# Embedding and decay stages as one, by batches, and the feed-forward weight sizes summed in the scan's group 0

**Trace summary.** How to read it: one execution, slowest core, us unless ns; L and a number is a source line. 1 busy time by engine, 2 the same in 40 slices (tenths; PEclk the granted TensorE clock), 3 DMA queues, 4 the chain that set the end, 5 groups by cost and what they waited for, 6 DMA issues and landing times. The chain is left out here.

```text
span 1627.0 us, 33111 instructions
## 1 busy us (share of the span) xinstructions
PE 1449.0 (89%) x8683; PEld 1049.3 (64%) x8706; DVE 1322.6 (81%) x2761; ACT 1178.8 (72%) x2889; POOL 550.7 (34%) x631
## 2 busy tenths in 40 slices
PE   3567999999999999999999999999999995389997
PEld 1245777776777777777777777777777774144443
DVE  5933698897988978888888888888888885788886
ACT  3642778787778787787887878878778872278886
POOL 5330233333333333333333323333333332145442
PEclk9998999999999999999999999999999997699999
DMA  8612233333333433333343343433434434400000
GB/s 297 224 52 72 98 118 122 123 121 114 111 117 122 121 112 121 116 123 118 117 122 111 120 125 106 128 113 120 123 108 130 123 90 152 190 8 21 26 19 33
DMA packets 103423, 182.62 MB, mean 112 GB/s; under 512 B 18112, under 2 KB 27712, under 8 KB 101504
## 3 DMA queue, kind: packets, MB, share of 16 engines
q1 hardware_dynamic: 102000, 177.06, 34.5%
q0 software_dynamic: 1280, 4.20, 0.8%
HBM read 165.35 MB, written 15.86 MB: 111 GB/s over the span
## 5 line engine op out<-in xcount | busy, mean ns | idle before, releaser
L835 ACT ACTIVATE m_t<-cum_row,cum_col 128x128 f32<-128x128 f32 x768 | 244.2, 391 | 39.5 <-issue 24.9
L727 PE MATMUL p_proj<-x_hi,wi_hi 128*128 128x512 f32 x768 | 238.4, 432 | 27.3 <-DVE conv L977 19.0
L1055 POOL TENSOR_TENSOR g_lo<-gate,g_hi 128x256 fp32r<-128x256 f32 x192 | 148.5, 773 | 224.7 <-issue 175.9
L973 DVE SCALAR_TENSOR_TENSOR conv<-p_proj,half,conv 128x511 f32<-128x511 f32 (+2 forms) x288 | 214.6, 745 | 6.8
L727 PE MATMUL p_proj<-x_lo,wi_hi 128*128 128x512 f32 x768 | 212.8, 399 | 0.0
L727 PE MATMUL p_proj<-x_hi,wi_lo 128*128 128x512 f32 x768 | 211.2, 397 | 0.0
L1049 POOL TENSOR_TENSOR y_acc<-y_acc,sq 128x256 f32<-128x256 f32 x192 | 142.6, 743 | 149.5 <-ACT sq L860 142.0
L727 PEld LDWEIGHTS p_proj<-x_hi,wi_hi 128*128 128x128 f32 x768 | 138.6, 190 | 69.4 <-DVE conv L977 34.1
L1017 DVE TENSOR_TENSOR c_dec<-e_row,c_t 128x512 f32<-128x512 f32 x192 | 137.0, 713 | 52.3 <-DMA e_row<-ecum_scratch 52.0
L1071 POOL TENSOR_TENSOR h_dec<-h_next,e_row 128x256 f32<-128x256 f32 x96 | 86.4, 901 | 257.7 <-DVE h_next L1024 257.7
L727 PEld LDWEIGHTS p_proj<-x_hi,wi_lo 128*128 128x128 f32 x768 | 145.6, 190 | 35.8
(11 more groups left out here) (182 smaller groups left out, 2901.4 us busy)
## 6 DMA issues: line engine op xcount, KB each, us to landing
cum_row<-cum_scratch SPq DMA_DIRECT2D x192, 256.0 KB, 3.2
e_row<-ecum_scratch SPq DMA_DIRECT2D x192, 256.0 KB, 3.4
w_raw<-in_w_ffn SPq DMA_DIRECT2D x12, 1024.0 KB, 8.1
stage<-in_w_in SPq DMA_DIRECT2D x48, 256.0 KB, 3.5
stage<-in_w_ffn SPq DMA_DIRECT2D x48, 256.0 KB, 3.9
stage<-in_w_out SPq DMA_DIRECT2D x24, 256.0 KB, 3.1
tern_scratch<-piece SPq DMA_DIRECT2D x48, 128.0 KB, 1.8
tern<-tern_scratch SPq DMA_DIRECT2D x12, 512.0 KB, 5.8
```

What stands on the lines that cost most here:

```text
L727: last = pe.matmul(out, w[c], x[c], start=(p == 0 and c == 0 and not begun), stop=(p == len(passes) - 1 and c == len(w) - 1 and not more))
L835: ins = act.activation(m_t[:, (s + 1) % 2, h, :], cum_row[:, h, :], ACT.Relu, scale=-1.0, bias=cum_col[:, at, h:h + 1])
L973: dve.scalar_tensor_tensor(out=cv[:, back:], in0=p_proj[j % 2][:, 0:SEQ - back], scalar=half[:, 6 * j + tap:6 * j + tap + 1], in1=cv[:, ba ...
L1055: pool.tensor_tensor(g_lo[:, (s - 1) % 2, :, :], gate[:, :, :], g_hi[:, (s - 1) % 2, :, :], ALU.subtract).then_inc(glo_done, 1)
```

**Timings so far.**

| what | value |
|---|---|
| median of three runs | 1629.43 us (1629.01 to 1630.01) |
| profiled execution: time, span | 1628.78 us, 1627.0 us |
| busy: PE, DVE, ACT, POOL | 1449.0, 1322.6, 1178.8, 550.7 us |
| mean granted TensorE clock | 0.976 of full speed |
| HBM read, written | 165.35 MB, 15.86 MB |

**Computes.**

```
h = W_eff[x]                       # W with 64 rows of deltas added; 2048 tokens of 512
xn = rms(layernorm(h)) * norm_w
z, xc, B, C, dt = split(xn @ in_proj_w.T, ...)         # 3072, 3072, 128, 128, 48 wide
xc = silu(conv4(xc)); dt = softplus(dt + dt_bias); A = -exp(A_log)
state = exp(A*dt) * state + B x xc;  y = C . state + D * xc     # 48 heads, 512 steps, 4 batches
h = h + (layernorm(h)) + (rms(y) * silu(z)) @ out_proj_w.T
s = mean(|w|); wq = round(tanh(w / (s + eps))) * arctanh(s)     # for w1, w2, w3 (1 M values each)
h = h + layernorm(h) + ...         # h passes through a gated feed-forward with wq
```

**Change tried.**

`embed` and `decays` become one block, `front`. The mask of trained rows is made from the gathered ids by 16 transposes, not from a broadcast load. Statistics are taken for tiles 0 to 7 and for 8 to 15; GpSimd multiplies by the norm weights and makes the residual with one operation; the projections of a batch follow its four tiles, and softplus, decay and cumulative sum go by halves. The scratch arrays are stored whole, in 3 DMAs where there were 36. The 12 chunks of weights are loaded into tiles of the output accumulator `acc` that group 0 has not reached yet, and summed by ScalarE in slots -4, -3, -2, -1, 0, 1, 2, 3, 5, 6, 8 and 9 of group 0; group 0 writes the accumulators where it added to zeros before. The logarithm for the weights' scale is taken in `ffn`.

```diff
-def embed(nc, d, k):
+def front(nc, d, k):
...
         @block.gpsimd
         def _(pool):
...
+            def normalised(t):
+                pool.wait_ge(xs0_ready, t + 1)
+                if t >= 2:
+                    pool.wait_ge(xt_done, t - 1)
+                pool.tensor_tensor(xs[:, t % 2, :], xs0[:, t % 4, :], norm_row[:, :], ALU.mult).then_inc(xs_ready, 1)
+
+            def residual(t):
                 if t >= 2:
                     pool.wait_ge(resid_stored[t % 2], 16 * (t // 2))
-                pool.tensor_tensor(resid[:, t % 2, :], h0[:, t, :], x1[:, t % 4, :], ALU.add
-                                   ).then_inc(resid_ready, 1)
+                pool.tensor_scalar(resid[:, t % 2, :], h0[:, t, :], root1[:, t:t + 1], shift[:, t:t + 1],
+                                   ALU.mult, ALU.add).then_inc(resid_ready, 1)
...
         @block.scalar
...
+            act.wait_ge(scales_ready, 1)
+            for t in range(4):
+                scaled(t)
+            for t in range(6):
+                high(t)
+                if t + 4 < HALF:
+                    scaled(t + 4)
+            act.wait_ge(scales_ready, 2)
+            scaled(8)
+            scaled(9)
+            evict(0)
+            high(6)
+            high(7)
+            scaled(10)
+            scaled(11)
+            evict(1)
+            b_tokens(0)
+            softplus(0)
+            for t in range(8, 14):
+                high(t)
+                if t + 4 < TILES:
+                    scaled(t + 4)
+            evict(2)
+            b_tokens(1)
+            high(14)
+            high(15)
+            evict(3)
+            b_tokens(2)
+            softplus(1)
+            b_tokens(3)
...
         @block.tensor
...
+            pe.wait_ge(hit_ready, 4)
+            for t in range(10):
+                deltas(t)
+            for t in range(6):
+                turn(t)
+                deltas(10 + t)
+            pe.wait_ge(bcd_lo_done, 1)
+            project(0)
+            turn(6)
+            turn(7)
+            products(0)
+            project(1)
+            for t in range(8, 14):
+                turn(t)
+            products(1)
+            project(2)
+            turn(14)
+            turn(15)
+            products(2)
+            project(3)
+            products(3)
...
 def mixer(nc, d, k):
...
+        SIZE_SLOTS = (-4, -3, -2, -1, 0, 1, 2, 3, 5, 6, 8, 9)
+        SIZE_PLACES = (1, 2, 3, 1, 2, 3, 1, 2, 3, 2, 3, 2)
+        SUM_SLOTS = (0, 4, 10)
...
+            def load_sizes(n):
+                place = SIZE_PLACES[n]
+                before = SIZE_PLACES[:n].count(place)
+                if before:
+                    sp.wait_ge(sized, max(m for m in range(n) if SIZE_PLACES[m] == place) + 1)
+                sp.dma_start(k["acc"][:, 4 * place:4 * place + 4, :].rearrange("p t c -> p (t c)"), d["w_ffn"][n]
+                             ).then_inc(size_in[place - 1], 16)
...
+                if isinstance(g, int) and g == 0 and s + 2 in SIZE_SLOTS and SIZE_SLOTS.index(s + 2) >= 3:
+                    load_sizes(SIZE_SLOTS.index(s + 2))
...
         @block.scalar
...
+                if isinstance(g, int) and g == 0 and s in SIZE_SLOTS:
+                    n = SIZE_SLOTS.index(s)
+                    place = SIZE_PLACES[n]
+                    at = k["acc"][:, 4 * place:4 * place + 4, :].rearrange("p t c -> p (t c)")
+                    act.wait_ge(size_in[place - 1], 16 * SIZE_PLACES[:n + 1].count(place))
+                    act.activation(at, at, ACT.Abs, accum_out=k["w_sum"][:, n:n + 1]).then_inc(sized, 1)
...
             def add_output(g, s):
...
-                dve.tensor_tensor(k["acc"][:, t, :], k["acc"][:, t, :], p_o[:, :], ALU.add).then_inc(acc_done, 1)
+                if isinstance(g, int) and g == 0:
+                    if t >= 4:
+                        dve.wait_ge(sized, 7 if t < 8 else 12)
+                    dve.tensor_copy(k["acc"][:, t, :], p_o[:, :]).then_inc(acc_done, 1)
+                else:
+                    dve.tensor_tensor(k["acc"][:, t, :], k["acc"][:, t, :], p_o[:, :], ALU.add).then_inc(acc_done, 1)
...
 def ffn(nc, d, k):
...
+            act.wait_ge(ln_in, 1)
+            act.activation(ath[:, :], ath[:, :], ACT.Ln).then_inc(ln_done, 1)
```

More of the change, by code:

```diff
@@ L86, in sem, with bank @@
         def sem(name):
[L87 to L93, removed]
+            return ctx.enter_context(nc.semaphore("fr_" + name))
+        def bank(name):
+            return ctx.enter_context(nc.psum_tensor(name, [P, 512], F32))
+        HALF = TILES // 2
+        HS = TOKENS // 2
+        h0 = k["acc"]
+        b_t = k["y_acc"]
+        w_hi, w_lo = k["bcd_hi"], k["bcd_lo"]
         id_col = sb("id_col", [P, TILES], I32)
@@ L100, in embed @@
         tok_wrap = sb("tok_wrap", [TRAINED, 1])
+        hit = sb("hit", [TRAINED, TOKENS], BF16)
         delta = sb("delta", [TRAINED, DIM])
@@ L114, in embed @@
[L114 to L127, removed]
+        dt_pre = sb("dt_pre", [HEADS, TOKENS])
+        soft = sb("soft", [HEADS, TOKENS])
+        cum = sb("cum", [HEADS, TOKENS])
+        cum_t = col_rep[:, :, :].rearrange("p t j -> p (t j)")[:, 0:TILES * HEADS].rearrange(
+            "p (g t h) -> p g t h", g=GROUPS, h=GH)
@@ new lines, in front @@
+        tri = sb("tri", [P, P])
+        dt_bias = sb("dt_bias", [HEADS, 1])
+        a_log = sb("a_log", [HEADS, 1])
+        neg_a = sb("neg_a", [HEADS, 1])
+        keep = xs0[0:HEADS, :, :].rearrange("p n c -> p (n c)")
+        p_delta = [bank(f"p_delta{i}") for i in range(2)]
+        p_xt = [bank(f"p_xt{i}") for i in range(2)]
+        p_proj = [bank(f"p_bcd{i}") for i in range(2)]
+        p_cb, p_bt = bank("p_cb"), bank("p_bt")
+        ids_in, delta_in, ident_in, norm_in = sem("ids_in"), sem("delta_in"), sem("ident_in"), sem("norm_in")
@@ new lines, in front @@
+        bcd_in, bias_in, tri_in, keep_in = sem("bcd_in"), sem("bias_in"), sem("tri_in"), sem("keep_in")
+        chain, ids_ready, rep_ready, turned = sem("chain"), sem("ids"), sem("rep"), sem("turned")
+        parts_ready, hit_ready, delta_done = sem("parts"), sem("hit"), sem("delta")
+        gathered = [sem(f"gathered{i}") for i in range(TILES // 2)]
+        bcd_hi_done, bcd_lo_done, added = sem("bcdhi"), sem("bcdlo"), sem("added")
+        scales_ready, shifts_ready = sem("scales"), sem("shifts")
@@ new lines, in front @@
+        xs0_ready, xs_ready, xt_done, hi_done, lo_done = sem("xs0"), sem("xs"), sem("xt"), sem("hi"), sem("lo")
+        resid_ready = sem("resid")
+        resid_stored = [sem(f"stored{i}") for i in range(2)]
+        proj_done, evicted, cb_done, cb_masked = sem("proj"), sem("ev"), sem("cb"), sem("cbm")
+        bt_done, bt_copied = sem("bt"), sem("btc")
+        a_ready, soft_a, soft_v, cum_ready, exp_ready = sem("a"), sem("softa"), sem("softv"), sem("cum"), sem("exp")
+        ct_done, ct_copied, stored, consts = sem("ct"), sem("ctc"), sem("scratch"), sem("consts")
@@ L138, in _ @@
[L138 to L145, removed]
+            sp.dma_start(id_col[:, :], d["id_col"]).then_inc(ids_in, 16)
+            sp.dma_start(k["ident"][:, :], d["ident"]).then_inc(ident_in, 16)
@@ L168, in _ @@
+            for t in range(HALF):
+                normalised(t)
+            pool.wait_ge(shifts_ready, 1)
+            for t in range(4):
+                residual(t)
+            for t in range(HALF, TILES):
+                normalised(t)
+                if t % 2:
+                    residual(4 + (t - HALF) // 2)
+            pool.wait_ge(shifts_ready, 2)
+            for t in range(HALF, TILES):
+                residual(t)
         @block.scalar
         def _(act):
-            act.wait_ge(bcd_loaded, 16)
@@ L187, in _ @@
[L187 to L192, removed]
-                act.wait_ge(xt_done, t + 1)
[L194 to L199, removed]
+                act.activation(xs0[:, t % 4, :], h0[:, t, :], ACT.Identity, scale=xscale[:, t:t + 1],
+                               bias=xshift[:, t:t + 1]).then_inc(xs0_ready, 1)
@@ new lines, in b_tokens, with softplus @@
+            def b_tokens(b):
+                act.wait_ge(bt_done, b + 1)
+                act.activation(k["b_tok"][:, b * CHUNKS:(b + 1) * CHUNKS, :],
+                               p_bt[:, :].rearrange("p (c m) -> p c m", m=P), ACT.Identity).then_inc(bt_copied, 1)
+            def softplus(i):
+                at = slice(i * HS, (i + 1) * HS)
+                act.wait_ge(evicted, 3 * (2 * i + 1) + 1)
+                act.activation(soft[:, at], dt_pre[:, at], ACT.Abs).then_inc(soft_a, 1)
+                act.wait_ge(soft_a, 3 * i + 1)
+                act.activation(soft[:, at], soft[:, at], ACT.Exp, scale=-1.0).then_inc(soft_a, 1)
+                act.wait_ge(soft_a, 3 * i + 2)
+                act.activation(soft[:, at], soft[:, at], ACT.Ln, bias=1.0).then_inc(soft_a, 1)
@@ new lines, in _ @@
+            b_tokens(3)
+            for i in range(2):
+                at = slice(i * HS, (i + 1) * HS)
```

(199 more changed lines are left out.)

326 lines of the change are left out of this document (91 added, 235 removed).

**Effect.** New time over old: 1.0092, so slower.

| | kernel before | kernel after |
|---|---|---|
| median | 1629.56 us (1629.01 to 1630.01) | 1644.99 us (1641.97 to 1645.89) |
| ratio, 95% interval | | 1.0092 (1.0074 to 1.0109) |
| profiled span | 1627.0 us | 1643.1 us |
| mean granted TensorE clock | 0.976 | 0.942 |

A forecast was written before the change was run, and what follows sets the result against it. Up to the scan the kernel was taken as bound by order, not by an engine; in the scan by TensorE, ScalarE close behind. Terms -18 + 5 + 8 + 1 = -4 us gave 1625 us, range 1611 to 1638 us.

The forecast's parts named there:

- the other 11 groups are unchanged: In the scan, all groups after group 0 were to keep their time: 0 us in the sum.
- The front: Ahead of the scan, weight loads, early waits, a barrier and a full pass go; the scan starts 18 us earlier, at 132 us.
- 15 us of waits: Ahead of the scan, TensorE's waits for first scales and for the softplus ahead of a tile's eviction, put at 15 us.
- a tail of 7 us: After the last projection, softplus, scan and stores were to take 7 us before the scan starts.
- The size sums in group 0: 12 sums on ScalarE, about 2.1 us each: four in the prologue cost +5 us, eight in later slots +8 us.
- The feed-forward's added microsecond: DVE's mean chain and the logarithm ahead of the feed-forward were to add 1 us.
- The sum: Whole kernel: -18 + 5 + 8 + 1 = -4 us, giving 1625 us.
- The strongest way to the other side: Group 0: 1 MB loads delay exp rows, size sums the in-order chain, +25 us; front saves only 15: 1639 us.

**Why the prediction was wrong.**

I had forecast 1625 us, 4 us faster; it is 1645 us, 15 us slower.

- **The step that failed: "the other 11 groups are unchanged".** I had put them at nothing. Their kernel code is the same but for three scratch loads, but the place of ScalarE's loop over the groups in its instruction stream is not. The trace records four ScalarE instructions fewer ahead of the loop than before, and at each of the loop's nine returns ScalarE now idles 4.5 to 5.4 us where it idled 2.6 to 3.1. TensorE idles 3.4 to 4.2 us where it idled 1.4 to 2.0, and its granted clock, 1.00 throughout these groups before, falls at each return (0.58 over six microseconds in the one looked at). A group takes 102.5 us in place of 100.0: over nine steps that is 22.4 us, more than the whole loss of 15 us. This is the main cause, and it was shown both ways. With four idle increments of a semaphore added ahead of ScalarE's loop, and nothing else, the changed kernel took 1625.94 us where the kernel before took 1631.69 us; the kernel before, with 123 of them, took 1648.49 us against 1631.69. With one, the changed kernel stayed at 1648.15 us. The reason behind it, a second load of instructions at each return, is inferred: the profile counts nine packets of instructions fewer with the four increments (120 for 129), and the second idle stretch, some 2 us, stands behind the loop's second instruction in the changed kernel, behind the first with one increment, and behind the third in the kernel before with 123. That is where one fixed border every 128 instructions would put it.
- **The front: right in kind, with two errors inside.** I had the scan start 18 us earlier, at 132 us; it started 23.6 us earlier (126.11 for 149.73 us). I had TensorE's projections and products done at 125 us (work of 98 us from 12 us on, 15 us of waits); they were done at 109 us, though its granted clock was only 0.59 from 20 to 60 us after the start. TensorE was busy for 84 us up to there. Behind them I had a tail of 7 us; it took 17 us (softplus, the cumulative sum, the last stores from 117 us on). So I had the work end 16 us too late and the tail 10 us too short, and only the difference of some 6 us shows in the sum.
- **The size sums in group 0: the right sign, too small, and priced at the wrong place.** I priced ScalarE's passes over the weights, 13 us in all (5 in the first four slots, 8 in the others). With the four increments in, leaving loads and passes out makes the scan up to group 1 16.6 us shorter; leaving out the passes alone makes it 2.2 us shorter. So most of the cost stays with the 12 MB of loads: ScalarE, which works in order, stands at the first landing for 7 us in the changed kernel, SyncE's queue stands up to 8.7 us for ScalarE's first pass, and the scan's rows land later beside the megabytes. I had named the delay of these rows, but only for the case on the other side. What the passes would cost without the loads is not known.
- **The feed-forward's added microsecond** did not show: from group 10's slot 14 to the end it is 368.8 us before and 367.9 after, and this stretch varies by more than that between runs (366.0 us with the four increments).
- **The sum.** -23.6 us and 18.3 given back leave -5.4 up to group 1; with 22.4 lost at the returns and 0.9 less at the end this is +16.1 us, the difference of the two spans. Up to group 1 my forecast came to -5 us, and -5.4 was measured. That is luck: 5.6 us too little saved in the front and 5.3 us too little given back in the scan cancel. So the changed kernel with its loop well placed gains 5.8 us, close to the 4 us that I had forecast, without the forecast's terms being right.
- **The strongest way to the other side**, 1639 us, had the front save only 15 us and group 0 cost 25 us. The front saved 23.6 us and group 0 gave back 18.3; the loss lay where no line of the diff is.

Left open: which part of the 2.5 us of a return is the lower clock's. Where TensorE idled 3.52 us and its clock stayed at 1.00 (once, in the run with one increment) the group took 102.3 us, and the other eight of that run 102.5 in the mean. So TensorE's longer idle, about 2.1 us, seems to make nearly all of it; but it is one return, and single groups of that run differ by over 1 us.

**What to carry to other kernels.**

Where a kernel loops, code that is added or taken away ahead of the loop moves the loop in the instruction stream of each engine that it is for. Look at the idle time of each engine at the loop's return and at the count of instruction packets, before and after, ahead of any other reading, and try a few idle instructions ahead of the loop. Two variants that differ in instruction count can't be compared by time alone when one return costs 2 us more than another. And when background work is moved into a busy stage, price its transfers and the places where in-order engines meet their landing, not only the passes over the data.

**What was new of the hardware.**

At a loop's return ScalarE idled 2.65 us in the kernel before and 4.81 us in the changed kernel; one load of instructions against two is what the packet counts (119, with four increments 120; 129) and the place of the second stretch point to. Four instructions of difference ahead of the loop made 1.3% of the kernel's time (1.0092 against 0.9962 of the kernel before). An idle stretch of TensorE of 1.3 to 2.1 us at a return left the granted clock at 1.00 at 34 of 36 returns of four runs; the two at which it fell, for some 3 us, had 2.02 and 2.11 us, and others with as much did not. Stretches of 3.4 to 4.3 us were followed by a lower clock at 26 of the 27 returns of three kernels (the one after, the one with a single increment, the shifted one of before).
